# The first channel block of a gated shift layer, taken in three passes over the tokens

**Profile.** One profiled execution on the slowest core, in us unless ns is written; L12 is line 12 of the kernel. 1 busy time (PEld: TensorE's weight loads), 2 busy tenths in 40 slices (PEclk: granted clock), 3 DMA queues, 4 the chain that ended last, 5 costly groups with the idle time before them and its releaser, 6 DMA issues.

```text
span 1130.0 us, 15916 instructions; the slowest of 8 cores (1125.5 to 1130.0 us)
## 1 busy us (share of the span) xinstructions
PE 1051.4 (93%) x5659; PEld 553.4 (49%) x5728; DVE 660.0 (58%) x666; ACT 367.0 (32%) x451; POOL 253.0 (22%) x433
## 2 busy tenths in 40 slices
PE   2699999999999999999999897489999999999996
PEld 1466666666665444454444443134444444444442
DVE  3165557555745888888888797775643364220022
ACT  4433333333333333332434332022441144113200
POOL 4221222212211323143222042122320132000000
PEclk9999999999999999999999999699999999999998
DMA  9846666655466789987998378634331232111011
GB/s 208 201 73 111 102 93 96 103 85 75 75 103 108 145 158 198 193 196 165 222 196 222 100 217 250 178 137 147 108 113 57 93 113 93 38 75 38 1 57 74
DMA packets 64909, 141.76 MB, mean 125 GB/s; under 512 B 5904, under 2 KB 22288, under 8 KB 64832
## 3 DMA queue, kind: packets, MB, share of 16 engines
q1 hardware_dynamic: 41792, 98.79, 28.4%
q0 software_dynamic: 23040, 41.95, 26.8%
HBM read 157.43 MB, written 25.23 MB: 162 GB/s over the span
## 4 chain that ended last, share of the span: by engine, by line
PE 82%; DVE 7%; DMA 4%; issue 4%; ACT 2%; POOL 2%; DVEq 0%; SPq 0%; POOLq 0%; ACTq 0%
PE G L661 50%; PE Op L716 15%; PE Hp L702 14%; DVE w2t L866 3%; DMA xs<-xin 2%; PE T L615 1%; DMA S<-w 1%; DMA S<-xo 1%; ACT Sb L1014 1%; DVE bnb L758 1%; PE Tb L642 1%; DVE bnb L759 1%; DVE S L832 0%; POOL chs L482 0%; DVE S L812 0%
## 5 line engine op out<-in xcount | busy, mean ns | idle before, releaser
L661 PE MATMUL G<-y1A,wb 128*128 128x347 bf16 (+2 forms) x1920 | 294.0, 314 | 0.7 <-ACT y1A L983 0.7
L661 PE MATMUL G<-y1B,wb 128*128 128x512 bf16 (+2 forms) x1317 | 278.4, 370 | 1.4
L716 PE MATMUL Op<-w2t,h 128*128 128x512 bf16 x1003 | 224.7, 383 | 23.7 <-DVE w2t L866 22.4
L661 PEld LDWEIGHTS G<-y1A,wb 128*128 128x128 bf16 x1920 | 187.1, 98 | 103.0 <-issue 2.6
L702 PE MATMUL Hp<-y2T,w1t 128*128 128x512 bf16 x1003 | 223.4, 381 | 2.0 <-ACT h L1096 0.9
L786 DVE TENSOR_TENSOR gb<-gb,v 128x2048 f32<-128x2048 f32 x64 | 146.7, 2293 | 127.4 <-ACT gb L1053 94.2
L661 PEld LDWEIGHTS G<-y1B,wb 128*128 128x128 bf16 x1344 | 131.1, 98 | 144.0
L716 PEld LDWEIGHTS Op<-w2t,h 128*128 128x128 bf16 x1024 | 100.8, 99 | 144.8 <-issue 27.8
L795 DVE TENSOR_TENSOR acc<-acc,gb 128x1040 f32<-128x1040 f32 (+1 forms) x128 | 158.0, 1234 | 18.4 <-DVE gb L786 5.9
L501 POOL DMA_DIRECT2D wb<-wg x160 | 88.1, 551 | 344.3 <-PE G L661 339.3
L702 PEld LDWEIGHTS Hp<-y2T,w1t 128*128 128x128 bf16 x1024 | 100.3, 98 | 121.3 <-issue 3.7
(11 more groups left out here) (69 smaller groups left out, 578.6 us busy)
## 6 DMA issues: line engine op xcount, KB each, us to landing
wb<-wg POOLq DMA_DIRECT2D x160, 256.0 KB, 5.4
HX<-w SPq DMA_DIRECT2D x38, 512.0 KB, 8.2
xs<-xin SPq DMA_DIRECT2D x17, 512.0 KB, 7.4
an_d<-an SPq DMA_DIRECT2D x16, 512.0 KB, 5.9
S<-xo SPq DMA_DIRECT2D x16, 512.0 KB, 4.0
S<-an_d SPq DMA_DIRECT2D x16, 512.0 KB, 5.4
x_d<-S SPq DMA_DIRECT2D x16, 512.0 KB, 2.6
S<-x_d SPq DMA_DIRECT2D x16, 512.0 KB, 3.3
```

The source lines that it names most:

```text
L661: t = e.matmul(G[g % 2][:, b * 512:b * 512 + n], wb[g % NW][:, ko * 128:(ko + 1) * 128], src[:, ko * w + c:ko * w + c + n], start=(ko == 0 ...
L716: t = e.matmul(Op[i % 2][:, oh * 512:(oh + 1) * 512], h[:, ko * 512 + sub * 128:ko * 512 + (sub + 1) * 128], w2t[:, ko * D + oh * 512:ko * ...
```

**Timings so far.**

- time, median of 3 runs: 1131.99 us (1131.42 to 1132.11)
- profiled execution, its own time: 1131.59 us
- its span, slowest core (4): 1130.0 us
- spans of the cores: 1125.5 to 1130.0 us
- granted TensorE clock, mean of the two dies' medians: 0.984 and 0.987
- PE, DVE, ACT, POOL busy: 93%, 58%, 32%, 22%
- `G` matmuls on the chain that ended last: 50% of the span
- TensorE waiting for normalised tiles in its transposes: 30.2 us in 9 waits

**Computes.**

```python
SHIFTS = (-32, -16, -4, -1, 1, 4, 16, 32)
def _L0_attn_ref(x, gate_W, value_W, gamma, beta):        # D = 1024, x is layer-normalised
    v = jnp.einsum('bld,ed->ble', x, value_W)
    stacked = jnp.stack([v] + [jnp.roll(v, -s, axis=1) for s in SHIFTS], axis=2)
    gates = jax.nn.sigmoid(jnp.einsum('bld,ed->ble', x, gate_W))
    gates = gates.reshape(B, L, n, D)                      # n = 9
    out = jnp.sum(stacked * gates, axis=2)
    ...                                                    # layer norm with gamma, beta
x = x + _layernorm(_L0_attn_ref(_layernorm(x), ...))
x = x + _layernorm(_L0_ffn_ref(_layernorm(x), ...))        # two matmuls, H = 4096, gelu between
```

**Modification.** Block 0 of the first half is taken in three passes over the columns: v columns 0 to 512, 512 to 896 and 896 to 1,168, gate columns 0 to 448, 448 to 832 and 832 to 1,040. Each pass goes through all ten weight tiles, so block 0 has 30 groups in place of 10, and every later count of a semaphore is raised by 20 groups. Pass 0 waits for token tiles 0 to 3, pass 1 for 4 to 6, pass 2 for 7 to 9; the tiles of the next pass are normalised and transposed between the groups of the present one. The weight tiles 0 to 9 are kept for all three passes, and are issued two at a time, from the start up to the fourth token tile.

```diff
 V_CUT = [(0, 512), (512, 896), (896, 1168)]      # new
 G_CUT = [(0, 448), (448, 832), (832, 1040)]      # new
 # gpsimd
-                    e.wait_ge(s_gmm, g - NW + 1)
+                    e.wait_ge(s_gmm, g - NW + 21)
...
-            for i in range(10):
+            load_w(1)
+            for i in range(4):
                 l1(i)
-                load_w(i + 1) if i < 9 else None
+                load_w(2 * i + 2)
+                load_w(2 * i + 3)
+            for i in range(4, 10):
+                l1(i)
 # tensor
+            def first_group(ps, kk):
+                n = 10 * ps + kk
+                a, b = V_CUT[ps] if kk == 0 else (32 + G_CUT[ps][0], 32 + G_CUT[ps][1])
+                if ps == 0:
+                    e.wait_ge(s_w[kk], 16)
+                if kk == 0:
+                    e.wait_ge(s_te, F["l1", (3, 6, 9)[ps]] + 1)
+                if n >= 2:
+                    e.wait_ge(s_gev, n - 1)
+                for ko in range(KO):
+                    t = e.matmul(G[n % 2][:, 0:b - a], wb[kk][:, ko * 128:(ko + 1) * 128],
+                                 y1A[:, ko * WA + a:ko * WA + b], start=(ko == 0), stop=(ko == KO - 1))
+                t.then_inc(s_gmm, 1)
...
-            for i in range(10):
+            for i in range(4):
                 fill_l1(i)
-            for g in range(NG):
-                if g == 0:
-                    e.wait_ge(s_te, F["l1", 9] + 1)
+            for ps in range(3):
+                for kk in range(10):
+                    first_group(ps, kk)
+                    if ps < 2 and kk in (3, 5, 7):
+                        fill_l1(4 + 3 * ps + (kk - 3) // 2)
+            for g in range(10, NG):
 # vector
+            def first_unit(ps, u):
+                q = 5 * ps + u
+                c0, c1 = G_CUT[ps]
+                n = min(c1, 1024) - c0
+                a, vv, vl, gt = acc[0], v[0], vL[0], gb[q % 2]
+                e.wait_ge(s_gev, 10 * ps + 2 + 2 * u)
+                if u == 0:
+                    t = e.tensor_tensor(a[:, c0:c0 + n], gt[:, c0:c0 + n], vv[:, 32 + c0:32 + c0 + n], MUL)
...
+                t = e.tensor_tensor(gp, gp, _ap(vv, 32 - s + c0, [[WB, 128], [2 * s, 2], [1, n]]), MUL)
...
+                for i in range(2):
+                    e.wait_ge(s_add, adds_q(q - 1) + i)
+                    e.tensor_tensor(a[:, c0:c1], a[:, c0:c1], gt[:, i * GW + c0:i * GW + c1],
+                                    ADD).then_inc(s_add, 1)
...
-            for i in range(10):
+            for i in range(5):
                 l1(i)
+            for ps in range(3):
+                for u in range(5):
+                    first_unit(ps, u)
+                    if ps == 0:
+                        l1(5 + u)
 # scalar
+            def first_evict(ps, kk):
+                n = 10 * ps + kk
+                p = G[n % 2]
+                e.wait_ge(s_gmm, n + 1)
+                if kk == 0:
...
+                q = 5 * ps + kk // 2
+                if q >= 2:
+                    e.wait_ge(s_add, adds_q(q - 2))
+                c0, c1 = G_CUT[ps]
+                c = GW if kk % 2 == 1 and kk > 1 else 0
+                e.activation(gb[q % 2][:, c + c0:c + c1], p[:, 0:c1 - c0], AF.Sigmoid).then_inc(s_gev, 1)
...
-            for i in range(10):
+            for i in range(4):
                 l1_norm(i)
                 if i >= 1:
                     l1_evict(i - 1)
-            l1_evict(9)
-            for g in range(NG):
+            l1_evict(3)
+            for ps in range(3):
+                for kk in range(10):
+                    if ps < 2 and kk in (2, 4, 6):
+                        l1_norm(4 + 3 * ps + (kk - 2) // 2)
+                    first_evict(ps, kk)
+                    if ps < 2 and kk in (3, 5, 7):
+                        l1_evict(4 + 3 * ps + (kk - 3) // 2)
+            for g in range(10, NG):
                 evict(g)
```

More of the change, by code:

```diff
@@ L30 @@
 NG = 160
+V_CUT = [(0, 512), (512, 896), (896, 1168)]
+G_CUT = [(0, 448), (448, 832), (832, 1040)]
 SB = 16512
@@ L40, in ug, with adds_q, muls_q @@
     return 10 * (U // 5) + 1 + 2 * (U % 5)
+def adds_q(q):
+    return 9 * (q // 5) + 1 + 2 * (q % 5)
 def adds(U):
-    return 9 * (U // 5) + 1 + 2 * (U % 5)
-def muls(U):
-    return 4 * (U // 5) + U % 5
+    return adds_q(U + 10)
+def muls_q(q):
+    return 4 * (q // 5) + q % 5
 JOB_U = [(42, 43, 44, 45), (46, 47, 48, 49), (51, 53, 55, 57), (59, 61, 63, 65), (67, 69, 71, 73)]
@@ L656, in group @@
                 e.wait_ge(s_w[g % NW], 16 * (g // NW + 1))
-                if g >= 2:
-                    e.wait_ge(s_gev, g - 1)
+                e.wait_ge(s_gev, g + 19)
                 for ko in range(KO):
@@ L697, in hidden @@
                 if m == 0:
-                    e.wait_ge(s_gev, 159)
+                    e.wait_ge(s_gev, 179)
                 elif m >= 3:
@@ L708, in output @@
                 if i == 0:
-                    e.wait_ge(s_gev, 160)
+                    e.wait_ge(s_gev, 180)
                     e.wait_ge(s_w2u, 16 * (oh + 1))
@@ L767, in l1 @@
                 stats(xs[i % 4], n, l1s[i % 4][0:n, 0:2]).then_inc(s_l1v, 1)
+            def first_unit(ps, u):
[6 more added lines that the diff above has]
+                    t = e.tensor_tensor(a[:, c0:c0 + n], gt[:, c0:c0 + n], vv[:, 32 + c0:32 + c0 + n], MUL)
+                    if ps == 2:
+                        t = e.tensor_tensor(a[:, 1024:1040], gt[:, 1024:1040], vl[:, 32:48], MUL)
+                    t.then_inc(s_add, 1)
+                    return
+                s = PAIR[u]
+                gp = _ap(gt, c0, [[2 * GW, 128], [GW, 2], [1, n]])
+                t = e.tensor_tensor(gp, gp, _ap(vv, 32 - s + c0, [[WB, 128], [2 * s, 2], [1, n]]), MUL)
+                if ps == 2:
+                    gl = _ap(gt, 1024, [[2 * GW, 128], [GW, 2], [1, 16]])
+                    t = e.tensor_tensor(gl, gl, _ap(vl, 32 - s, [[80, 128], [2 * s, 2], [1, 16]]), MUL)
+                t.then_inc(s_mul, 1)
+                e.wait_ge(s_mul, muls_q(q))
+                for i in range(2):
+                    e.wait_ge(s_add, adds_q(q - 1) + i)
+                    e.tensor_tensor(a[:, c0:c1], a[:, c0:c1], gt[:, i * GW + c0:i * GW + c1],
+                                    ADD).then_inc(s_add, 1)
             def unit(U):
@@ L772, in unit @@
                 a, vv, vl, gt = acc[dgi % 2], v[dgi % 2], vL[dgi % 2], gb[U % 2]
-                e.wait_ge(s_gev, ug(U) + 1)
+                e.wait_ge(s_gev, ug(U) + 21)
                 if u == 0:
@@ L791, in unit @@
                 w = 1040 if lookup else 1024
-                e.wait_ge(s_mul, muls(U))
+                e.wait_ge(s_mul, muls_q(U + 10))
                 for q in range(2):
@@ L843, in w1_block @@
                     e.wait_ge(s_te, F["y2", 0] + 1)
-                    e.wait_ge(s_gmm, 80)
+                    e.wait_ge(s_gmm, 100)
                     e.wait_ge(s_tf, F["l1", 17] + 1)
@@ L857, in w2_block @@
                 if i == 0:
-                    e.wait_ge(s_gmm, NG)
+                    e.wait_ge(s_gmm, NG + 20)
                     e.wait_ge(s_tf, F["acc", 15, 1] + 1)
@@ L900, in chain @@
                 step_e(j)
-            for i in range(10):
+            for i in range(5):
                 l1(i)
+            for ps in range(3):
[3 more added lines that the diff above has]
+                        l1(5 + u)
             n_w1 = 0
-            for U in range(80):
+            for U in range(5, 80):
                 unit(U)
@@ L1026, in y2_evict @@
                        _ap(Tb[tbank(f)], 0, [[1024, 128], [128, KO], [1, 128]])).then_inc(s_te, 1)
+            def first_evict(ps, kk):
[3 more added lines that the diff above has]
+                if kk == 0:
+                    if ps < 2:
+                        c0, c1 = V_CUT[ps]
+                        e.copy(v[0][:, c0:c1], p[:, 0:c1 - c0]).then_inc(s_gev, 1)
+                    else:
+                        e.copy(v[0][:, 896:1056], p[:, 0:160])
+                        e.copy(vL[0][:, 32:80], p[:, 160:208])
+                        e.copy(vL[0][:, 0:32], p[:, 208:240])
+                        e.copy(v[0][:, 1056:1088], p[:, 240:272]).then_inc(s_gev, 1)
+                    return
+                q = 5 * ps + kk // 2
[4 more added lines that the diff above has]
+                e.activation(gb[q % 2][:, c + c0:c + c1], p[:, 0:c1 - c0], AF.Sigmoid).then_inc(s_gev, 1)
             def evict(g):
@@ L1030, in evict @@
                 p = G[g % 2]
-                e.wait_ge(s_gmm, g + 1)
+                e.wait_ge(s_gmm, g + 21)
                 if kk == 0:
```

**Forecast.** DMA was taken to bound the first 40 us. Pass 0's start at 23 us plus 36.2 and 2, with 1 us for waits, ended block 0 at 62 us against 78.6, a 17 us gain: 1115 us, from 1109 to 1122.

**Effect.** New time over old: 0.9907, so faster.

The changed kernel takes 1121.82 us against 1131.7 us before (medians of four executions each), so it is 9.9 us faster. One of its four took 1209.3 us, with one die at a lower granted clock, and the ratio of the others is 0.9907, 95% interval 0.9894 to 0.9921. The prediction was 1115 us (1109 to 1122). The profiled execution took 1121.14 us with a span of 1119.3 us on core 4, the core that was also the slowest one before (1130.0 us); the mean of the eight cores' spans fell by 11.2 us.

The account below looks back on a forecast made before the run.

Parts of the forecast that it names:

- DMA bounds the first 40 us, and the groups start when the token tiles are in: Kernel start: two queues take 50.2% and 44.8% of the DMA engines to 45 us; TensorE's groups begin only at 40.44 us.
- Pass 0 begins at 23 us: Block 0's start: tile 3's transposes end at 20.2 us, then the y1A copy and about 2 us for weights.
- the 2 us set aside for weights ahead of the tiles: Before pass 0: about 2 us more because weights now go ahead of token tiles 2 and 3 in the DMA.
- The weights are there by 35 us and don't stop pass 0 after that: Pass 0: weight 9 is there at about 35 us, when pass 0 should end near 40.
- the strongest way to a slower kernel: Passes 0 and 1 at half pace, held up by weights, 30 and 26 us: 1139 us; slower by over 0.2%: 0.04.
- Block 0 takes 36.2 us of full pace, 2 us for the slow first group and 1 us for waits and small groups, so it ends 17 us earlier: Block 0, from its start at 23 us: ends at 62 us against 78.6 us before.
- the 1 us: Block 0: 1 us added for waits on single weights and small groups, taking its end from 61.2 to 62 us.
- Nothing is saved in work: Block 0: its columns stay the same; only the start of its groups moves.
- VectorE doesn't bind: Pass 0: a unit has 1.0 us of multiplies and as much of adds, beside 3 us of TensorE.
- What TensorE gains comes straight off the end: From 40.44 us TensorE is busy without a gap, so its earlier start should shorten the kernel fully; gain 17 us.

**Why the prediction had the direction and missed the size.**

The main cause: block 0's matmuls start 17.5 us earlier (mean of the eight cores, 39.31 to 21.79 us), as four token tiles suffice for them instead of ten. Of that, 5.5 us go back inside the block, which becomes longer (42.6 to 48.1 us), and on the slowest core 1.26 us more go at 625 us to a slower clock (0.7 in the mean of the cores). The mean span fell by 11.2 us and that of the slowest core by 10.7. In the medians the kernel is 9.9 us faster (1131.7 to 1121.8 us), not 17. The time lies at the very end of the range that was given (1109 to 1122); no term of the sum led there, only the width of the range.

- **DMA bounds the first 40 us, and the groups start when the token tiles are in.** Right. The two queues held 95% of the DMA engines up to 45 us. With the weights issued sooner in the one-pass kernel, the tiles came later and the groups began 3.5 us later. With three passes but all ten tiles first, the kernel took 1133.57 us against 1132.61 us of the kernel before beside it: the passes alone give nothing.
- **Pass 0 begins at 23 us.** Right: 22.32 us on core 4. Of the 2 us set aside for weights ahead of the tiles one or a little more was real: with the old order of the weights the start was 20.84 us (mean of the cores), against 21.79 and 22.43 us in two executions with the new order.
- **The weights are there by 35 us and don't stop pass 0 after that.** Right, and only because they are issued ahead: DMA is all but idle from about 34 us to 40 us (a share of 0.04). With the three passes kept and the weight loads put back behind each tile's root, TensorE waited 12.2 us for weights inside pass 0 and the kernel took 1139.25 us. The prediction had named that case as the strongest way to a slower kernel, TensorE held up by weights and at half pace through two passes, with 1139 us. The number is partly luck: on core 4 the granted clock was 0.67 and 0.50 in the 20 us from 40 us on, but in pass 0 alone, and the waits made up the rest. It did not say that the new order of the weights is what keeps the kernel out of it. The same order without the passes costs 4 us (1136.83 us), as it only delays the tiles. The two halves of the change pay together or not at all.
- **Block 0 takes 36.2 us of full pace, 2 us for the slow first group and 1 us for waits and small groups, so it ends 17 us earlier.** This is the step that failed. From the first group to the first group of block 1 core 4 took 44.0 us, not 39.2. Two terms were missing or too small. The six transposes of tiles 4 to 9 had stood ahead of the first group, where TensorE was idle, and now stand among the groups. Done twice, they made the block 2.0 us longer. And the waits in pass 0, for which the 1 us was meant, were 1.8 us on their own (1.02 and 0.83 us on core 4, and the block was 1.8 us shorter without them). "Nothing is saved in work" was right, but work moved from idle time to the path.
- **VectorE doesn't bind.** This failed too, in pass 0. The prediction counted the unit at 2.0 us beside 3 us of TensorE. It took 2.5 us with its adds, and the statistics of tiles 5 to 9 (about 1.6 us each), which stand between the units, were left out. That makes 4.1 us. The load alone would have done no harm for these few rounds, but the results of the statistics pass through GpSimd and come back as a normalisation ahead of the sigmoids that VectorE waits for. The units came every 4.46 us against about 3.6 us of TensorE. With the statistics of tiles 5 and 6 taken ahead of the first unit the kernel took 1119.55 us, 2.3 us less. VectorE still took 4.0 us a round there, and TensorE no longer waited in pass 0.
- **What TensorE gains comes straight off the end.** True to 625 us, where core 4 still had its full 12.0 us. Then TensorE waits 3.1 us, its granted clock drops, and over the 8 us around this it was 0.58 after the change against 0.79 before: 1.26 us gone. The Trainium skill ("TensorE: Matmul & The Clock Gate", section "What's actually happening") describes two states, 1.2 GHz when idle and 2.4 GHz when busy. The granted clock of 0.50 in the middle of that stretch on core 4 is the lower one, and the trace agrees. Why core 4 got more of it after the change isn't settled. The cores of one execution differ as much: the same two transposes were 3.9 to 6.9 us apart. That the end hangs on this place is shown: with the two transposes next to each other the kernel took 1117.98 us.

Of the 5.5 us by which the block grew, 1.8 are the ring, 2.0 the transposes and 0.5 the passes themselves, each from its own run. About 1.2 us are left unassigned. In the changed kernel's own rows the six transposes take 2.5 us on core 4, each from its start to the next group's, which would leave 0.7. The block's length differs by 1.5 us from core to core in one execution (47.4 to 48.9 us), so that much can't be resolved here. TensorE did not stay at half pace in the changed kernel: on core 4 the slow stretch lasted about 4.5 us from 22.3 us.

**What to carry to other kernels.**

When a start is moved ahead of work that used to run in idle time, price that work again: it is now on the path, and every engine that did it in a straight line does it in between. Follow the orders of all engines around one round of the loop; a ring through three engines can take longer than any of them is busy (4.46 us a round here, where the busiest had 4.1), and it is broken by taking one small item (here the statistics of two tiles) ahead of the loop. If loads are issued by an engine that also takes part in the ring, issue them ahead of it; without that the early start gave a kernel of 1139.25 us, slower than before.

**What the hardware showed that was not expected.**

- GpSimd's power of 128 single values took 0.57 us (24.15 us on core 4 of the changed kernel) where VectorE was idle or in statistics, and 1.24 us (36.46 us on core 4) and 1.43 us (31.81 us) where VectorE's multiply of two SBUF operands ran beside it; both ended 0.42 to 0.43 us after the multiply. The Trainium skill ("SBUF — State Buffer", section "SBUF: two separate sides") says that the two engines share a port pair which one of them holds for a whole instruction, and the trace agrees. It lengthens each round of the ring's GpSimd part by about 0.7 us.
- TensorE's first matmuls run at half pace though the granted clock of that stretch is given as 1.00: in the changed kernel core 4's first eight of 512 columns come 0.43 us apart, which is 1.2 GHz. Here the granted clock alone would have hidden it.
- The same 3.1 us without work for TensorE was followed by a half-clock stretch in some cores and none in others: on core 0 of the changed kernel the granted clock stayed 1.00 from 618 to 633 us and the two transposes were 3.9 us apart, on core 4 it was 0.50 from 625 to 631 us.
